# Adaptive-layernorm block on one Trainium2 core: a third pair of score banks, operands expanded by DMA, fewer filler matmuls

### What does this kernel compute?

```python
h = layernorm(x) * (1 + ca) + sa                  # x [4, 512, 128]
x = x + ga * attn(h)
h = layernorm(x) * (1 + cb) + sb
x = x + gb * ffn(h)                               # 8 experts, F = 344, the best 2 per row

# attn: 16 heads of 8 channels
q, k = l2_normalize(xn @ w_q), l2_normalize(xn @ w_k)      # per head
resonance = 0.5 + 0.5 * tanh((q @ k.T - 0.27) * 15)        # [b, h, 512, 512]
modulation = resonance * gate_q[..., :, None] * gate_k[..., None, :]
return (modulation @ v) @ w_o + b_o
```

### Which lines change?

The three banks `R` become one, and the two free ones become a third pair of score banks, so that scores n may be written once the tanh of n - 3 is done (it was n - 2). The operand rows are made by transfers from the turned q and k (`qkT`) straight to `QA` and `KA` on SyncE's queue: eight of 32 rows for each quad, 120 in all. Only the first quad of the first batch is still made by matmuls and copies. Of the 42 filler matmuls on zeros four stay, in the last batch; the two in front of each batch's value sum go too. The value sum of a batch after the first is put in the bank of the logits. The pieces between the steps are at other steps, and `h` and `hn` of a batch are turned two batches ahead rather than one; the order on VectorE and GpSimd follows.

```diff
+    QKV_STEPS = ((2, 3, 4, 5), (0, 2, 3, 4), (0, 2, 3, 4))
+    H_STEP, HN_STEP, H1_STEP, HN1_STEP = 13, 15, 0, 1
+    GATE_STEPS, CSUM0_STEP = (6, 5, 5, 5), 7
+    GT_STEP, TURN_STEPS = 8, ((10, 11), (9, 10), (9, 10))
-    HEAT_STEPS = (5, 6, 7, 8, 9, 10, 11, 12, 14)
-    HEAT_LAST = (1, 2, 3, 4, 5, 6, 7, 8, 9, 10, 11, 12, 13, 14, 15)
+    HEAT_STEPS = ((), (), (), (3, 7, 11, 15))
+    SPAIRS = 3
...
-        S = ctx.enter_context(nc.psum_tensor("S", [P, 2, 2, 512], F32))
+        S = ctx.enter_context(nc.psum_tensor("S", [P, SPAIRS, 2, 512], F32))
-        R = ctx.enter_context(nc.psum_tensor("R", [P, 3, 512], F32))
+        R = ctx.enter_context(nc.psum_tensor("R", [P, 512], F32))
...
         def _(sp):
+            def expand(b, i):
+                sp.wait_ge(hi_ready, 2 * (b + 1))
+                sp.wait_ge(*freed("kT", b))
+                if b >= 1:
+                    sp.wait_ge(scores_ready, 2 * (STEPS * (b - 1) + TT * (i + 1)))
+                rows = slice(32 * i, 32 * i + 32)
+                for term in range(TERMS):
+                    q, k = (qkT_hi, qkT_lo)[term // 2], (qkT_hi, qkT_lo)[term % 2]
+                    sp.dma_start(QA[term::TERMS, i].bitcast(F32), q[rows, 0].bitcast(F32)).then_inc(expanded[i], 16)
+                    sp.dma_start(KA[term::TERMS, i].bitcast(F32), k[rows, 1].bitcast(F32)).then_inc(expanded[i], 16)
+
+            load_weights(0)
+            load_weights(1)
+            for i in range(1, QUADS):
+                expand(0, i)
+            for b in range(B - 1):
+                n = NW // B * b
+                for m in (2, 3, 4):
+                    load_weights(n + m)
+                for i in range(QUADS):
+                    expand(b + 1, i)
+                load_weights(n + 5)
+            load_weights(NW - 2)
+            load_weights(NW - 1)
...
             def scores(b, s):
-                if kt == 0:
-                    pe.wait_ge(*freed("q", b, i))
-                    pe.wait_ge(*freed("k", b, i))
+                if b == 0 and s == 0:
+                    pe.wait_ge(*freed("q", 0, 0))
+                    pe.wait_ge(*freed("k", 0, 0))
+                elif kt == 0:
+                    pe.wait_ge(expanded[i], 32 * TERMS * (b + 1 if i else b))
                 for pr in range(2):
                     n = 2 * (STEPS * b + s) + pr
-                    if n >= 2:
-                        pe.wait_ge(tanh_ready, n - 1)
+                    if n >= SPAIRS:
+                        pe.wait_ge(tanh_ready, n - SPAIRS + 1)
...
             for b in range(B):
                 for s in range(STEPS):
                     scores(b, s)
+                    for key in pieces(b, s):
+                        piece(*key)
+                    if s in HEAT_STEPS[b]:
+                        mm(AV[:], zeros[:], warm[:], start=False, stop=False)
                     if s > 0:
                         values(b, s - 1)
-                        if s in (HEAT_STEPS if more else HEAT_LAST):
-                            mm(AV[:], zeros[:], warm[:], start=False, stop=False)
...
         @block.vector            # the order in batches 1 and 2, after the change
             for b in range(1, B - 1):
...
+                post_logit(b - 1)
+                choose(b - 1)
+                prep_lo(b + 1)
                 if b + 2 < B:
                     norms_center(b + 2)
+                ranks(b - 1)
                 if b + 2 < B:
                     norms_h(b + 2)
                     norms_h_stats(b + 2)
+                    prep_hT(b + 2)
+                addresses(b - 1)
+                row_weights(b - 1)
                 for i in range(QUADS - 1):
                     value_operand(b + 1, i)
                 value_sums(b + 1)
+                if b + 2 < B:
+                    norms_hn(b + 2)
+                weights(n + 2)
                 weights(n + 3)
                 if b + 2 < B:
+                    prep_xnT(b + 2)
```

More of the change, by code:

```diff
@@ L58, in adaln_block @@
     STEPS = QUADS * TT
-    GATE_STEP, TURN_STEP, OPERAND_STEPS, SUMS_STEP = 8, 9, (12, 13, 14, 15), 5
     HEAT_START = (6, 20, 8, 4)
[L61 to L66, removed]
-    HEAT_STEPS = (5, 6, 7, 8, 9, 10, 11, 12, 14)
-    HEAT_LAST = (1, 2, 3, 4, 5, 6, 7, 8, 9, 10, 11, 12, 13, 14, 15)
+    QKV_STEPS = ((2, 3, 4, 5), (0, 2, 3, 4), (0, 2, 3, 4))
+    H_STEP, HN_STEP, H1_STEP, HN1_STEP = 13, 15, 0, 1
+    GATE_STEPS, CSUM0_STEP = (6, 5, 5, 5), 7
+    GT_STEP, TURN_STEPS = 8, ((10, 11), (9, 10), (9, 10))
+    PROJ_STEP = 1
+    H2T_STEPS = (0, 7, 7, 4)
+    LOGIT_STEPS = (0, 8, 8, 6)
+    RANK_STEPS = (0, 12, 12, 8)
+    TURN_W_STEPS = (0, 11, 11, 7)
+    HEAT_STEPS = ((), (), (), (3, 7, 11, 15))
     LAST_CENTER, LAST_NORM, LAST_TURN, LAST_LOGIT, LAST_RANK = 0, 1, 2, 3, 5
-    FIRST_STEPS = (1, 4, 5)
     MODS_FIRST = 4
+    SPAIRS = 3
+    TERMS = 4
     NG = 2 * HEADS
@@ L247, in adaln_block @@
         gvsum_ready = sem("gvsum_ready")
+        expanded = [sem(f"expanded{i}") for i in range(QUADS)]
         ring_full = sem("ring_full")
@@ L342, in adaln_block, with csum_key, pieces @@
         use("kT", 0)
-        operand_uses(0, 0)
+        use("q", 0, 0)
+        use("k", 0, 0)
+        FIRST = len(order)
+        def csum_key(b):
+            return ("logit", b - 1) if b else ("csum", 0)
+        def pieces(b, s):
+            if b + 1 < B and s in QKV_STEPS[b]:
+                yield "qkv", b + 1, QKV_STEPS[b].index(s)
+            if b == 0 and s == H1_STEP:
+                yield "h", 1
+            if b == 0 and s == HN1_STEP:
+                yield "hn", 1
+            if b >= 1 and s == PROJ_STEP:
+                yield "wo", b - 1
+            if s == GATE_STEPS[b]:
+                yield "gate", b
+            if b == 0 and s == CSUM0_STEP:
+                yield "csum", 0
+            if b >= 1 and s == H2T_STEPS[b]:
+                yield "h2T", b - 1
+            if b >= 1 and s == LOGIT_STEPS[b]:
+                yield "logit", b - 1
+            if b + 1 < B and s in TURN_STEPS[b]:
+                yield ("qT", "kT")[TURN_STEPS[b].index(s)], b + 1
+            if b >= 1 and s == RANK_STEPS[b]:
+                yield "rank", b - 1
+            if b + 2 < B and s == H_STEP:
+                yield "h", b + 2
+            if b + 2 < B and s == HN_STEP:
+                yield "hn", b + 2
@@ L344, in adaln_block @@
         for b in range(B):
-            more = b + 1 < B
             for s in range(STEPS):
[L347 to L371, removed]
@@ L372, in adaln_block @@
+                for key in pieces(b, s):
+                    use(*key)
         use("wo", B - 1)
@@ L375, in adaln_block, with bank_number, use_before @@
         use("rank", B - 1)
+        LAST = len(order) - 4
+        def bank_number(n):
+            return 1 if n >= LAST else n % 3 if n < FIRST else 0
         def ring_bank(*key):
-            return 0 if key in order[-4:] else USE[key] % 3
+            return (R[:], S[:, SPAIRS - 1, 0], S[:, SPAIRS - 1, 1])[bank_number(USE[key])]
+        def use_before(*key):
+            n = USE[key]
+            for m in range(n - 1, -1, -1):
+                if bank_number(m) == bank_number(n):
+                    return order[m]
+            return None
         @block.sync
@@ L400, in _, with load_weights @@
             sp.wait_ge(consts_ready, 1)
-            for n in range(NW):
+            def load_weights(n):
                 if n >= 2:
@@ L418, in load @@
                 sp.dma_start(xg[:, j % XRING], xrows[bass.ds(row, P)]).then_inc(gathered[j % XRING], 16)
+            for i in range(QUADS):
+                sp.wait_ge(expanded[i], 32 * TERMS * (B if i else B - 1))
             sp.wait_ge(table_ready, 1)
@@ L581, in _ @@
                             ALU.mult).then_inc(gab_ready, 1)
+            gated(1)
             weights(2)
-            gated(1)
+            norm(2, 0)
             norm(2, 1)
@@ L587, in _ @@
             weights(3)
-            weights(4)
             norm2(0)
@@ L592, in _ @@
             squares(2, 1)
+            weights(4)
             second_rows(0)
+            unit_qk(2)
             weights(5)
-            unit_qk(2)
+            gated(2)
             norm(3, 0)
+            norm(3, 1)
+            residual(1)
             weights(6)
-            gated(2)
-            norm(3, 1)
             weights(7)
-            residual(1)
             store_rows(0, (0,))
-            weights(8)
             norm2(1)
@@ L607, in _ @@
             squares(3, 1)
+            weights(8)
             second_rows(1)
+            unit_qk(3)
             weights(9)
-            unit_qk(3)
-            weights(10)
             gated(3)
@@ L614, in _ @@
             residual(2)
+            weights(10)
             store_rows(1, range(TOP))
@@ L666, in full, with turned_qk @@
                 act.wait_ge(ring_full, USE[key] + 1)
[L667 to L678, removed]
+                return ring_bank(*key)
+            def turned_qk(b, a):
+                r = full(("qT", "kT")[a], b)
```

(162 more changed lines are left out.)

43 lines of the change are left out of this document (12 added, 31 removed).

### What did one profiled run look like?

One profiled execution on the slowest core, in us unless ns is written; L12 is line 12 of the kernel. 1 busy time (PEld: TensorE's weight loads), 2 busy tenths in 40 slices (PEclk: granted clock), 3 DMA queues, 4 the chain that ended last, 5 costly groups with the idle time before them and its releaser, 6 DMA issues.

```text
span 302.4 us, 6181 instructions
## 1 busy us (share of the span) xinstructions
PE 263.9 (87%) x1788; PEld 161.8 (54%) x1803; DVE 199.1 (66%) x666; ACT 187.7 (62%) x309; POOL 137.3 (45%) x179
## 2 busy tenths in 40 slices
PE   2789799999999999999998999889999999999600
PEld 1364444334544344544333422378899999999500
DVE  7879766975589896886836355197764545545246
ACT  2262587999678998688995689633444554554200
POOL 6210923581154436349774117523677554454500
PEclk9999999999999999999999999999999999999955
DMA  5300063011101001001111001122233332200083
GB/s 120 108 1 0 2 165 96 0 48 50 41 7 47 24 6 57 25 23 34 37 54 57 24 7 50 46 65 72 73 108 94 93 84 66 60 30 37 35 285 140
DMA packets 19928, 17.93 MB, mean 59 GB/s; under 512 B 4233, under 2 KB 16585, under 8 KB 19897
## 3 DMA queue, kind: packets, MB, share of 16 engines
q1 hardware_dynamic: 15656, 11.75, 14.1%
q0 software_dynamic: 2272, 4.72, 4.4%
q10 hardware_dynamic: 1968, 1.07, 1.2%
HBM read 10.75 MB, written 6.78 MB: 58 GB/s over the span
## 4 chain that ended last, share of the span: by engine, by line
PE 62%; DVE 19%; ACT 7%; issue 7%; DMA 2%; POOL 0%; POOLq 0%; DVEq 0%; ACTq 0%
PE AV L1366 13%; PE S L1353 8%; PE R L1504 7%; ACT tanh L721 5%; PE AV L1491 3%; PE R L1336 3%; PE S L1472 3%; PE R L1315 3%; PE R L1301 3%; PE S L1477 2%; PE S L1473 2%; PE S L1474 2%; PE S L1476 2%; PE S L1475 2%; PE R L1491 2%
## 5 line engine op out<-in xcount | busy, mean ns | idle before, releaser
L721 ACT ACTIVATE tanh<-S 128x1024 f32<-128x1024 f32 x128 | 123.4, 1027 | 24.5 <-PE S L1353 23.9
L1366 PE MATMUL AV<-tanh,gvz 128*32 128x512 f32 x512 | 68.4, 605 | 0.3 <-issue 0.3
L1353 PE MATMUL S<-QA,KA 32*128 32x512 f32 x256 | 51.7, 489 | 4.2 <-ACT tanh L721 3.0
L632 POOL DMA_INDIRECT yrows<-proj,qkT x39 | 37.5, 960 | 34.8 <-DVE proj L1273 31.6
L748 ACT ACTIVATE sg<-S 128x344 f32<-128x344 f32 x39 | 17.9, 458 | 42.4 <-PE S L1477 42.4
L1264 DVE SCALAR_TENSOR_TENSOR hid<-sg,qkT,S 128x344 f32<-128x344 f32 x39 | 22.3, 572 | 30.0 <-ACT sg L748 29.7
L558 POOL DMA_INDIRECT xrows<-h2x,addr x32 | 31.3, 980 | 23.0 <-DVE h2x L1028 13.8
L1504 PE MATMUL R<-wd,hidT 128*128 (+1 forms) x234 | 32.6, 275 | 0.0
L1353 PEld LDWEIGHTS S<-QA,KA 32*128 32x128 f32 x256 | 21.6, 181 | 18.3 <-ACT tanh L721 11.8
L485 POOL TENSOR_TENSOR rstd<-ve,mhalf 128x4 f32<-128x4 f32 x12 | 12.5, 1045 | 41.2 <-DVE ve L820 41.1
L1504 PEld LDWEIGHTS R<-wd,hidT 128*128 128x128 f32 (+1 forms) x234 | 29.2, 191 | 0.2 <-issue 0.2
(11 more groups left out here) (200 smaller groups left out, 541.7 us busy)
## 6 DMA issues: line engine op xcount, KB each, us to landing
qkT<-xrows SPq DMA_DIRECT2D x39, 66.0 KB, 1.9
wraw<-in_L_ffn_Wg SPq DMA_DIRECT2D x8, 172.0 KB, 2.4
wraw<-in_L_ffn_Wu SPq DMA_DIRECT2D x8, 172.0 KB, 2.2
xin<-in_L_attn_x SPq DMA_DIRECT2D x4, 256.0 KB, 3.2
wd<-in_L_ffn_Wd SPq DMA_DIRECT2D x8, 128.0 KB
room<-yrows SPq DMA_DIRECT2D x4, 256.0 KB, 4.4
gvz<-yrows ACTq DMA_DIRECT2D x4, 256.0 KB, 5.1
out_x<-xin SPq DMA_DIRECT2D x4, 256.0 KB, 2.0
```

Source lines behind the costliest of these rows:

```text
L632: pool.indirect_dma_start(yrows, bass.IndirectOffsetOnAxis(ap=xg.bitcast(I32)[:, j % XRING, D:D + 1], axis=0), yv[:, j % YRING], None).the ...
L721: a.activation(tanh[:, n % 4], S[:, pr], ACT.Tanh, bias=-THRESHOLD * SHARPNESS, scale=SHARPNESS).then_inc(tanh_ready, 1)
L1353: last = mm(S[:, pr, u], KA[r0:r0 + 32, i, kt * P:(kt + 1) * P], QA[r0:r0 + 32, i, :], start=True, stop=True)
L1366: last = mm(AV[32 * lane:32 * lane + 32, :], gvz[:, kt, i, lane], tanh[:, n % 4, lane % 2], start=s == 0, stop=s == STEPS - 1)
```

### How fast was the old version?

| what | us |
|---|---|
| time, median of 3 runs (lowest, highest) | 305.69 (304.75, 306.14) |
| the profiled execution's own time | 304.49 |
| its span | 302.4 |
| first and last start of a score tanh (128 of them) | 31.8, 192.8 |
| from 44 to 187: PE, ACT, DVE, POOL busy, of 143.0 | 136.28, 118.85, 101.90, 68.49 |
| from 80 to 115: PE, ACT, DVE, POOL busy, of 35.0 | 34.02, 29.50, 29.99, 15.32 |
| from 115 to 151: PE, ACT, DVE, POOL busy, of 36.0 | 34.95, 29.55, 27.60, 22.59 |

### What was predicted before the run?

PE and ScalarE were taken to bound the attention, each with a floor of about 130 us; with waits, batches of 36, 38, 37 and 34 us make 145 in place of 162, giving 289 us, range 281 to 299.

### What happened to the run time?

Run time went up by 6.6%.

| | before | after |
|---|---|---|
| time, median (lowest, highest), us | 305.91 (304.75, 308.43) | 326.35 (324.9, 327.84) |
| ratio after to before, 95% interval | | 1.0657 [1.0566, 1.0747] |
| the profiled execution's own time, us | 304.49 | 327.84 |
| its span, us | 302.4 | 326.1 |
| first score tanh starts, last one ends, us | 31.8, 193.9 | 33.1, 216.6 |

A forecast was written before the change was run, and what follows sets the result against it.

The forecast's parts named there:

- the price of that line: SyncE's queue: next batch's transfers stand behind a weight load waiting for GpSimd, costing 2 to 4 us at two batch boundaries.
- The 16 us that were to be gained: Attention falls to 145 us from 162, nothing gained or lost before or after; kernel 289 us.
- The prediction's floors: Attention: ScalarE about 130 us, 124 of it 128 tanhs; PE 32.5 us a batch, also 130; neither would be met.
- the 38 and 37 of the forecast: Attention by batch: 36, 38, 37 and 34 us estimated for the four batches, 145 in all.
- The third pair of score banks: Attention: with two pairs, each piece PE does between scores shows as ScalarE idle time, 21.7 us before its tanhs.
- The counter-case, the clock: Attention without fillers: half clock, 3 us bare PE steps in a third of 64, adds some 20 us; slower 0.09.
- The one bank for all pieces: Attention: one piece bank makes PE wait for VectorE's evictions; VectorE loses only about 3 us a batch.

### Why was the prediction wrong?

**The cause of the loss.** The changed kernel took 326.35 us against 305.91 because the transfers that make the score operands share SyncE's queue with the loads of expert weights, in an order in which each holds up the other. With the order of that queue changed alone (as many transfers and bytes, the same banks, the same four fillers) the kernel took 304.32 us: 22.0 us, all of the loss. In the trace the queue issued nothing for 18.1 us at a weight load that waited for GpSimd; for the last 12 of them the rows for the third batch's first operands lay ready. TensorE then stood 5.8 us for the transfer, and ScalarE 9.4 us, of which by my estimate 3.6 would have remained with the operands there. From the end of the third batch into the last, 32 transfers kept the queue for 21 us, and the weight load behind them held VectorE 5.6 us and, through it and TensorE, ScalarE 6.8. How the 22.0 us divide between these places was not measured by a run.

**The step that failed: the price of that line.** The prediction saw that transfers "stand behind a weight load that waits for GpSimd late in the batch" and priced that at 2 to 4 us at two batch boundaries. It called the transfers work "which no compute engine carries", and gave their issue no time. Three things were missing. The issue itself: 0.59 us for one transfer and 0.64 from one to the next, so eight for a quad are 5.1 us and all 120 about 77 us of one queue. The other direction, weights behind transfers. And the start: in the first batch the second quad's transfers stood behind a wait for GpSimd's pads (until 39.0 us) and eight other issues, until 43.4 us, and ScalarE was idle 5.8 us and then 2.1 us there. With the other order the four batches became 5.2, 7.1, 5.5 and 3.9 us shorter, 21.7 in all, where 4 to 8 had been allowed for.

The Trainium skill, in "DMA: Bandwidth & Descriptors", section "Issuing engines are not separate DMA queues", says that the time a sequencer takes to start a DMA is usually small beside the DMA itself. Here it is 0.64 us beside 2.1 us to the landing, and eight in a row cost more than one landing; the measurement decides.

**The 16 us that were to be gained: also wrong, but for another reason.** Without any of the transfers (every quad used the operands of the first) the kernel still took 303.49 us, not 289; the attention took 160.7 us, not 145. The prediction's floors were sums of busy time, 130 us for TensorE and for ScalarE, with 15 us for all waits on top and TensorE at full clock throughout. In the traces TensorE has less to do, but it works in order and now stops for results of VectorE: 14.9 us in all with the queue in the better order, against 2.8 us in the kernel before. Behind the longer stops its granted clock is at half for some microseconds; six of the 64 groups of value matmuls took 1.8 to 1.9 us for 1.06, 5.0 us more.

That the places of these pieces are a part of the missing gain is shown by moving three of them to where their inputs are ready, with the better queue order kept: 300.43 us in place of 304.32. It is not the sum of the stops that fell, which was 15.0 us, but their length in the second and third batches, where none was above 1.4 us and the clock stayed at full speed; ScalarE's idle time before its copies of q and k fell from 10.1 to 4.2 us. These two batches then took 38.8 and 38.0 us, near the 38 and 37 of the forecast. The remaining 11 us lie in the first and last batches, 42.7 and 37.5 us where 36 and 34 were forecast, and no run took them apart.

**The third pair of score banks, taken from the piece banks: nothing measurable.** The prediction took it that every piece between scores shows as idle time of ScalarE because two pairs are too few. With the better queue order, two pairs and three piece banks took 305.6 us, three pairs and one piece bank 304.32, with overlapping intervals of the ratio. A third pair holds one more tanh, about 1 us of ScalarE's work, and the stops of TensorE for VectorE are up to 2.7 us.

**The counter-case, the clock: right that it falls, wrong on why and how much.** The prediction's way to a slower kernel was that without fillers the clock falls to half. It did fall, from 0.974 to 0.892 in the mean. But with the fillers put back the changed kernel took 326.09 us, the same, and the kernel before with only four fillers took 305.41, the same as with 42. With the better order of the queue the mean was 0.930 and the time was that of the kernel before. So the lost fillers are not what made the kernel slower. In these traces the clock is low behind TensorE's longer stops, for transfers and for VectorE, and a filler that stands behind a wait in the same engine's order does not fill it. The Trainium skill, in "TensorE: Matmul & The Clock Gate", section "HAM oscillation — how this bites in real kernels", describes matmuls that return to the low clock after each wait for a DMA. This trace agrees: in the first batch of the changed kernel the granted clock was 1.00 when TensorE began to wait 5.06 us for a transfer and half at its end, and the eight value matmuls behind it took 1.94 us instead of 1.06.

**The one bank for all pieces.** The prediction expected it to make TensorE wait for evictions. The waits for VectorE did come: 14.9 us, against 5.5 us with three piece banks and the same queue. But with the single bank and the better queue order the kernel took 304.32 us, and three piece banks took no less, so the single bank is not what made it slower. That it is free is not shown, since that run also gave up the third pair and TensorE waited 10.0 us for ScalarE in it; two pairs with a single piece bank were not run.

### What carries over to other kernels?

Work that is moved off busy engines to a DMA queue is not free until the queue has been scheduled: count the transfers, give each its issue time from a trace, and walk the queue's program order, asking of each wait in it what stands behind and is already wanted. Put the transfers of a critical operand ahead of prefetches that wait for a slow engine, and do not let a long burst of them stand ahead of a prefetch that is soon needed. When an in-order engine gets less to do, its floor is no longer its busy time but the chain of results it stops for; place each piece after its input, and look for slower matmuls behind the longer stops. And a group that is busy longer is not always a slower one: read the clock beside it, since the group may be standing in its midst for another engine.

### What did the runs show of the hardware?

- The issue time on SyncE's queue did not follow the bytes: 0.59 us for a 64 KB transfer of 32 rows from SBUF to SBUF, 0.33 to 0.96 us for the 172 KB weight loads that the timelines show.
- In the kernel with the better queue order, TensorE's stops of 1.72, 2.48, 1.72 and 2.72 us were followed by matmuls at the half clock (scores 0.80 us for 0.51, values 1.83 to 1.94 for 1.06), and its four stops of 1.0 to 1.2 us were not. In the kernel before, whose longest stop on a piece was 1.2 us, 42 fillers against four made no measurable difference of time.
